# Middle layers of a graph network: the one-hot selection moves from VectorE to ScalarE

## The diff under test

ScalarE gets a new stage, `places`, for layers 1 and 2. It writes |in_window - column| of the four tiles into a new buffer `away` with four Abs activations (128 columns each), waits for them, and writes Relu(1 - away) into the selection buffer in one activation of 512 columns: 1 where the place equals the column, 0 elsewhere, as both are whole numbers. The stage stands at lag -1, ahead of `rows_by_y0` of the same group, so ScalarE's step i is selection of i+1, rows of i+1, hidden layer of i+3. It waits for the sums that read this selection buffer two groups before, and for its own last Relu. TensorE waits for `places_out` beside `messages_done`. VectorE's call of `select` in these layers is taken out; layer 0 and the second pass of layer 3 keep theirs.

```diff
--- before.py
+++ after.py
@@ -133,6 +133,7 @@
         window_i = sb("window_i", [P, UNITS], I32)
         unit_i = sb("unit_i", [P, MORE], I32)
         column = sb("column", [P, P])
+        unity = sb("unity", [P, 1])
         place = sb("place", [P, UNITS + MORE])
         put_i = sb("put_i", [P, ALL_TILES], I32)
         ident = sb("ident", [P, P])
@@ -223,7 +224,7 @@
             "attr_in0", "attr_in1", "key_in0", "hid_mm", "hid_out", "fc_mm", "fc_out", "keys_read", "turned_keys",
             "rows_mm", "edges_done", "run_mm", "run_out", "weights_scaled",
 
-            "scalars_in0", "scalars_in1", "hidden_mm", "hidden_out", "weights_mm", "rows_out", "messages_done",
+            "scalars_in0", "scalars_in1", "hidden_mm", "hidden_out", "weights_mm", "rows_out", "places_out", "messages_done",
             "sums_mm", "sums_added", "acc_zeroed", "acc_whole", "acc_turned", "acc_in_sbuf", "acc_mm", "acc_out",
             "p2_in0", "p2_in1", "p2_messages", "p2_mm", "p2_added",
 
@@ -284,6 +285,7 @@
             v.msg = g(2, GROUP * 385)
             v.sel = g(2, GROUP, P)
             v.t1, v.t2 = g(GROUP, 3, V), g(GROUP, V)
+            v.away = fore[:, DEPTH * GROUP * DIM:DEPTH * GROUP * DIM + GROUP * P].rearrange("p (t n) -> p t n", t=GROUP)
             v.got = fore[:, 0:DEPTH * GROUP * DIM].rearrange("p (b t c) -> p b t c", b=DEPTH, c=DIM)
             return v
 
@@ -825,6 +827,24 @@
                                    scale=(8 ** -0.5, 0.25)[l - 1]).then_inc(s.hidden_out, 1)
                 return stage
 
+            def places(l):
+                at = (l - 1) * ALL_GROUPS
+
+                def stage(g):
+                    b = g % 2
+                    if g >= 2:
+
+                        act.wait_ge(s.sums_mm, 2 * (at + g - 1))
+                    if g:
+
+                        act.wait_ge(s.places_out, at + g)
+                    for t in range(GROUP):
+                        e = g * GROUP + t
+                        act.activation(W.away[:, t, :], column[:], ACT.Abs, bias=in_window[:, e:e + 1], scale=-1.0).then_inc(act_own, own.step())
+                    act.wait_ge(act_own, own.n)
+                    act.activation(W.sel[:, b], W.away, ACT.Relu, bias=unity[:], scale=-1.0).then_inc(s.places_out, 1)
+                return stage
+
             def rows_by_y0(l):
                 at = (l - 1) * ALL_GROUPS
 
@@ -899,7 +919,9 @@
             for l in (1, 2):
                 prep(l)
                 barrier(act, "act")
-                unrolled(ALL_GROUPS, [(-1, rows_by_y0(l)), (-3, hidden_out(l))])
+                unrolled(ALL_GROUPS, [(-1, places(l)), (-1, rows_by_y0(l)), (-3, hidden_out(l))])
+                act.wait_ge(act_own, own.n)
+                act.sem_inc(act_own, own.reset())
                 barrier(act, "act")
                 post_windows(l)
                 barrier(act, "act")
@@ -1136,6 +1158,8 @@
                     b = g % 2
 
                     pe.wait_ge(s.messages_done, at + g + 1)
+
+                    pe.wait_ge(s.places_out, at + g + 1)
                     for i in range(2):
                         u = 2 * g + i
                         if u >= 3:
@@ -1374,6 +1398,7 @@
             V_.tensor_copy(column[:], U.columnI).then_inc(dve_own, c.step())
             V_.tensor_copy(spare[:], U.trashI[:, 0:1]).then_inc(dve_own, c.step())
             V_.memset(U.one, 1.0).then_inc(dve_own, c.step())
+            V_.memset(unity[:], 1.0).then_inc(dve_own, c.step())
             dve.wait_ge(dve_own, c.n)
             V_.tensor_scalar(U.lane, spare[:], 1.0, -float(ROWS), ALU.mult, ALU.add).then_inc(dve_own, c.step())
 
@@ -1664,7 +1689,6 @@
                     if g >= 2:
 
                         dve.wait_ge(s.sums_mm, 2 * at + 2 * g - 2)
-                    select(g, W.sel[:, b]).then_inc(dve_own, c.step())
                     w, scaled = wmm(b), W.by_y0[:, b]
                     rows = W.got[:, g % DEPTH]
                     xs, xv = rows[:, :, 0:S], rows[:, :, S:DIM].rearrange("p t (i c) -> p t i c", c=V)
```

## The computation

```python
h = jax.nn.silu(edge_scalars @ fcW1 * (1.0 / np.sqrt(RAD)))      # hidden layer, 64 wide
w = h @ fcW2 * (1.0 / np.sqrt(HID))                              # 192 weights per edge
wA, wB, wC, wD = (w[:, :64], w[:, 64:128], w[:, 128:160], w[:, 160:192])
xs = f_s[edge_src]                                               # gathered rows
xv = f_v[edge_src]
outA = wA * xs * y0
outD = wD * jnp.einsum('eud,ed->eu', xv, y1) * INV3
outB = wB[:, :, None] * xs[:, :, None] * y1[:, None, :]
outC = wC[:, :, None] * xv * y0[:, :, None]
edge_feat = jnp.concatenate([outA, outD, outB.reshape(-1, MUL0 * 3), outC.reshape(-1, MUL1 * 3)], axis=1)
agg = jax.ops.segment_sum(edge_feat, edge_dst, num_segments=n)
```

## Baseline

| what | value |
| --- | --- |
| time, median of 3 runs | 8558.78 us (8557.21 to 8561.68) |
| the profiled execution: own time, span | 8561.14 us, 8559.4 us |
| TensorE products, busy | 7214.6 us (84%) |
| VectorE busy | 6853.2 us (80%) |
| ScalarE busy | 3359.9 us (39%) |
| GpSimd busy | 4928.9 us (58%) |
| one-hot selections of 128x512 on VectorE, all layers that use them | x624, 427.9 us, mean 686 ns |
| mean granted TensorE clock | 0.886 |

### One profiled run, no edit

The page is one execution under the profiler, slowest core; times in us unless marked ns, Lnnn a source line. Parts: engine busy times, 40 slices in busy tenths (PEclk is TensorE's granted clock), DMA queues, the critical chain, the costliest instruction groups (busy, mean ns, idle before and its releaser), DMA issues. The chain is left out here.

```text
span 8559.4 us, 111370 instructions
## 1 busy us (share of the span) xinstructions
PE 7214.6 (84%) x32226; PEld 4855.1 (57%) x32226; DVE 6853.2 (80%) x20357; ACT 3359.9 (39%) x8451; POOL 4928.9 (58%) x4078
## 2 busy tenths in 40 slices
PE   3999999994799999789999956988888889895567
PEld 1444444443454555545555545877877777785455
DVE  5999999994577777667777756888888888887885
ACT  1444444441332333323323324565565555553000
POOL 0777777771466676266666606676677667662000
PEclk9999999995699999789999967999999898897886
DMA  4999999995122222022222203332222222221342
GB/s 165 159 164 166 163 162 166 165 165 142 43 57 58 58 57 57 20 62 60 59 60 60 59 8 83 75 80 74 77 79 79 72 76 77 74 77 43 114 136 80
DMA packets 459615, 776.94 MB, mean 91 GB/s; under 512 B 96641, under 2 KB 310886, under 8 KB 458758
## 3 DMA queue, kind: packets, MB, share of 16 engines
q0 software_dynamic: 274944, 469.50, 28.3%
q1 hardware_dynamic: 178166, 299.52, 11.2%
q10 hardware_dynamic: 5904, 0.79, 0.1%
HBM read 464.60 MB, written 304.85 MB: 90 GB/s over the span
## 5 line engine op out<-in xcount | busy, mean ns | idle before, releaser
L588 POOL DMA_INDIRECT fore<-node_table,src_i x1664 | 1755.8, 1055 | 943.1 <-issue 480.2
L1332 DVE TENSOR_TENSOR work<-work 128x384 f32<-128x384 f32 (+4 forms) x4726 | 1788.9, 408 | 150.3 <-ACT work L922 66.9
L628 POOL DMA_INDIRECT src_sum<-work,put_i x832 | 1331.8, 1601 | 632.3 <-ACT work L812 464.0
L1146 PE MATMUL bank<-work 128*128 128x384 f32 (+1 forms) x3328 | 1345.5, 552 | 81.7 <-DVE work L1332 65.3
L588 POOL DMA_INDIRECT fore<-src_table,src_i x784 | 899.6, 1147 | 771.2 <-DVE work L1332 347.2
L1332 DVE TENSOR_TENSOR work<-work,y 128x384 f32<-128x384 f32 (+2 forms) x2548 | 971.3, 432 | 318.4 <-ACT work L934 184.7
L1146 PEld LDWEIGHTS bank<-work 128*128 128x128 f32 x3328 | 668.3, 211 | 842.7 <-issue 398.9
L588 POOL DMA_INDIRECT fore<-dst_table,dst_i x784 | 920.2, 1174 | 239.0 <-issue 239.0
L1332 DVE TENSOR_TENSOR work<-work,bank 128x384 f32 (+6 forms) x2080 | 901.0, 433 | 169.7 <-remote 92.1
L824 ACT ACTIVATE work<-bank 64x512 f32<-64x512 f32 x416 | 245.7, 591 | 1783.1 <-PE bank L1113 1083.8
L1072 PE MATMUL bank<-work 128*128 128x480 f32 x1664 | 793.3, 612 | 3.9 <-DVE work L1332 3.5
(11 more groups left out here) (240 smaller groups left out, 12931.0 us busy)
## 6 DMA issues: line engine op xcount, KB each, us to landing
edge_h<-work SPq DMA_DIRECT2D x196, 320.0 KB
work<-edge_h SPq DMA_DIRECT2D x196, 320.0 KB, 2.8
work<-keys SPq DMA_DIRECT2D x196, 256.0 KB
fore<-node_table,src_i POOLq DMA_INDIRECT x1664
work<-in_edge_attr SPq DMA_DIRECT2D x196, 128.0 KB
src_sum<-work SPq DMA_DIRECT2D x4, 6240.0 KB, 40.6
work<-src_sum SPq DMA_DIRECT2D x100, 240.0 KB, 3.4
src_sum<-work,put_i POOLq DMA_INDIRECT x832
```

The lines of the kernel that those rows point to most:

```text
L588: return pool.indirect_dma_start(dst, None, table, bass.IndirectOffsetOnAxis(ap=idx, axis=0), bounds_check=bound, oob_is_err=True)
L628: pool.indirect_dma_start(src_sum[t], bass.IndirectOffsetOnAxis(ap=put_i[:, e:e + 1], axis=0), E.run[:, g % 2, t * 480:(t + 1) * 480], Non ...
L1146: last = nc.tensor.matmul(o, W.sel[:, b, t, :], W.msg[:, b, t * f:(t + 1) * f], start=t == 2 * i, stop=t == 2 * i + 1)
L1332: return V_.tensor_tensor(o, p, q, op)
```

## On the chip

Slower: a run takes 1.1% more time than it did.

The changed kernel is slower by about 1.1%: 8651.26 us in the median of 10 runs (8623.11 to 8702.31) against 8559.66 us of the kernel before, measured beside it (10 runs, 8549.05 to 8586.03); ratio 1.0107, 95% interval 1.0087 to 1.0126. The difference of the medians is 91.6 us. The profiled execution took 8647.1 us, with a span of 8645.4 us, 86.0 us above the 8559.4 us of before.

A forecast was written before the change was run, and what follows sets the result against it. It took TensorE's 5.27 us steady group as the bound, with the loop feeding it lengthened to 5.45 us. About 0.1 us plus 0.13 us for stalls, 0.23 us x 416 groups, is 96 us: 8650 us, range 8540 to 8790.

The forecast's parts named there:

- VectorE's relief: Middle layers: VectorE loses about 0.6 us of selection a group, but already idles 0.58 us, so this alone shortens nothing.
- The opposing case: Middle layers: a lighter VectorE catches up sooner after stalls, saving 0.3 us a group, 8434 us; faster given 0.22.
- The size of the stage: ScalarE's queue between evacuation and rows: four Abs about 1.3 us plus Relu about 0.6 us, 1.9 us.
- The lengthened loop: Two-group loop feeding TensorE: 3.55 + 1.9 = 5.45 us against 5.27, so 5.36 us a group, about 0.1 more.
- The slack: Between VectorE finishing a message (3012.03) and TensorE coming to it (3013.75): 1.7 us to spare before the change.
- The lost slack against stalls: Middle layers: the slack that absorbed stalls is gone, estimated at another 0.13 us a group.
- ScalarE's doubled instructions: ScalarE, with 109.9 us of waits put down to no engine, gets twice the instructions; counted within the 0.13 us.

## Looking back

### Why the prediction was right, and where a step of it was off

**The main cause.** The new ScalarE stage stands in its queue between the evacuation of the hidden layer, which TensorE releases, and the scaling of the gathered rows, which VectorE waits for. Its 1.93 us lie on a loop TensorE - ScalarE - VectorE - TensorE that had only 1.65 us to spare: VectorE had finished a group's message 1.65 us before TensorE's sums of it started (median), and with the new stage 0.06 us before. With the stage cut to 0.62 us at the same place that slack was 1.03 us and the loss was gone (ratio 0.9991, 0.9970 to 1.0012, against 1.0117, 1.0062 to 1.0173, for the changed kernel on the same chip). With the two stages swapped, and not one instruction less, a steady group (one without a stall) took 5.27 us again instead of 5.27 and 5.60 us in turn, and the loss was 0.60% instead of 1.17%, with intervals that overlap on that chip.

**That VectorE's relief would not pay: right.** VectorE lost 0.61 us of work a group, and the prediction expected nothing from that. It read this from the 0.58 us for which VectorE already waited in a steady group. With VectorE's selection simply left out of the kernel before, and nothing added to ScalarE, the ratio was 1.0021 (0.9998 to 1.0045). The opposing case, that a lighter VectorE catches up sooner and wins 0.3 us a group, fell with that. One thing in it is true: once the ScalarE stage is there, the relief seems to be worth about 0.8%, since the kernel with the stage and with VectorE's selection kept came to 1.0194 (1.0158 to 1.0230). A reading that fits, but was only argued: ScalarE's scaled rows, which in the changed kernel end 3.83 us after the hidden-layer product (1.90 before), leave VectorE, which has the whole of the next group's first half to do as well, no room of its own.

**The size of the stage: right.** 1.9 us was estimated from the pitch of the row scalings and from the evacuation; the rows moved from 0.49 to 2.42 us after the evacuation's start, 1.93 us. In parts: four Abs 1.30 us (3021.92 to 3023.22), Relu 0.63 us (3023.22 to 3023.85). The Trainium skill, page "VectorE: DVE Perf Modes", section on the TRN2 errata, gives 224 cycles plus the number of columns at 1.2 GHz for a ScalarE operation from SBUF to SBUF (its speed-up factor taken as 1). As an estimate by that page, four of 128 columns and one of 512 are 1.17 + 0.61 = 1.79 us; the trace has 1.93 us with the wait for the last Abs in it, and its pitch of the row scalings (160 columns, about 0.32 us) agrees with the page.

**The lengthened loop: mechanism right, its term too small.** The prediction let the new stage lengthen a loop that goes round once in two groups, and so had a steady group at (5.27 + 5.45) / 2 = 5.36 us. Measured were 5.60 and 5.27 in turn, 5.43 us on average, so 0.16 us a group and not 0.1. Worked out, a loop over two groups is the stretch from a hidden-layer product's end to the sums that need it, and TensorE's round from there to the end of a later hidden-layer product. The prediction took 5.27 us for that round and left out that from the start of the sums to the end of the hidden-layer product it is 5.34 us (median, before the change), as products overlap the next ones by 0.07 us; and from the product's end to the sums it took 5.53 us instead of 5.45 (3021.39 to 3026.92). 5.34 + 5.53 is the 10.87 us that two groups took. The slack, which the prediction put at 1.7 us, is 1.65 us by the recorded starts of the sums.

**The lost slack against stalls: its size stays open, and a part of its reason was wrong.** The prediction put 0.13 us a group, 54 us in all, on stalls that the loop could no longer absorb, and named ScalarE's doubled instructions beside it. In the two profiles of the first chip this is too large: in groups over 6.5 us the excess over 5.27 us is 352 us before and 365 us after, 13 us or 0.03 us a group, while all other groups together rose from 23 to 76 us, 53 us. On the other chip it is too small: there the changed kernel has 517 us in groups over 6.5 us, and with VectorE's selection kept 501 us, while the kernels of that chip that keep the slack, or 1.03 us of it, have 396 us (VectorE's selection left out and nothing added), 335 us (stage cut to 0.62 us), 393 us (stage behind the rows and its result unread) and 424 us (stage behind the rows). From 396 to 517 us is 0.29 us a group, against 19 us in all (27 to 45 us) in the other groups. Both chips show a loss of 1.1 to 1.2%, but one profile of each kernel does not tell how it divides.

ScalarE's doubled instructions did not bring more such waits on the first chip: its idle time that no engine of the core ended did not grow, though it runs 5 more activations a group. Waits over both layers (total us, times, longest), before:

```profile
ACT work L824 <- remote: 417.0, 65, 14.7
```

and after, where VectorE's wait for ScalarE's rows has become the longest in total:

```profile
DVE work L1356 <- ACT work L860: 556.7, 292, 4.0
...
ACT work L826 <- remote: 285.8, 69, 8.7
```

**The total.** 8650 us predicted (the terms add up to 8655), 8651.26 us measured. The closeness is partly luck: layers 1 and 2 grew by 70.7 us in the profile where the prediction had 96, and the other 15 us of the profiled 86 came in stages that the change leaves alone. In that profile the term for the steady round was too small (53 us measured in the groups up to 6.5 us, about 42 predicted) and the one for stalls too large (13 against 54).

**What stays open.** With ScalarE's selection behind the rows 0.6% remained, in longer groups and not in the steady ones. When nobody read that selection it was 0.2%, as without any work on ScalarE, but the two intervals overlap, and only 9.4 us of TensorE's waits ended directly with the selection.

### What to carry to other kernels

An engine that is busy 39% of the time can still hold the loop: before work is moved to it, find in its queue which wait releases it and which engine waits for what comes next, and compare the slack of that stretch (here 1.65 us) with the length of the new work (1.93 us). Independent work belongs behind the operation that others wait for, not ahead of it. And a relief of an engine that already waits in the steady round is worth nothing by itself, here 1.0021 with its work left out altogether.

### What the runs showed of the hardware that was not expected

TensorE's products signalled later than their recorded ends, in every kernel. In the kernel before (first chip) ScalarE started the evacuation of the hidden layer over 0.3 us after the product had ended, with itself and its buffer free, 117 times, 287 us in all; 135 times and 253 us in the changed one, with ten activations a group on ScalarE instead of five. One of them, in the timeline of the kernel before:

```profile
3058.41 1.07 PE L1113 MATMUL bank<-work,w_fc 8*64 8x512 f32 x2
3060.07 4.51 PE L1146 MATMUL bank<-work 128*128 128x384 f32 x8 [0.59 <-DVE work L1332]
...
3065.79 0.59 ACT L824 ACTIVATE work<-bank 64x512 f32<-64x512 f32 x1 [8.11 <-remote]
```

The product ends at 3059.48 by the profile, and the evacuation starts 6.31 us later. The Trainium skill, page "Perfetto Trace Analysis", section "Tensor Engine Instruction (MATMUL, LD_WEIGHTS)", says that the end of a TensorE instruction in a profile is computed from its size, and that the semaphore is only updated once PSUM has acknowledged the writes; these rows agree with an end that is a model. What delayed these signals was not tried; it is not a lower clock, as the granted clock was full (2.4 GHz) during the product in 116 of the 117 cases. VectorE started late in the same way (3055.09, after 1.06 us that no engine ended, on weights whose products end at 3053.22), and long groups, not the steady round, hold most of the time above 5.27 us a group (352 of 375 us before). They go with the late signals: 94 of the 102 groups over 6.5 us had such a late evacuation in them or in the group before, against 100 of the 312 others.

Long groups hold more than waits. In the rows above TensorE stood idle for 0.59 us, and its eight products for the sums then took 4.51 us, where in steady groups they take 2.85: the granted clock fell to half (1.2 GHz) at 3061.10 and was full again at 3064.52. Over the two layers of the kernel before, the mean granted clock was 0.74 in groups over 6.5 us and 0.997 in all others, and TensorE's idle time was only 147 of the 352 us that the long groups took above 5.27; the rest is products at the lower clock. Of the 75 stretches of half clock in these layers, 68 began shortly after TensorE had been idle for over 0.5 us. The change did not add to them on the first chip: the clock stood at half for 579 us of the two layers before and for 555 us after. On the other chip, where the changed kernel has more in long groups, it was 607 us with VectorE's selection left out and nothing added, and 692 us in the changed kernel.
